# Last chunk of a routed feed-forward kernel: scatters in one run, eight result buffers, token tiles alternating with weights, one count of landed results

## The chip, the cores and the metric

One core of a Trainium2 chip runs the whole kernel. The metric is device time in microseconds (us), the median of three executions. A trace of one execution is read here. Engines are named as in the profile: PE (TensorE matmul), PEld (its weight load), DVE (VectorE), ACT (ScalarE), POOL (GpSimd), SP (SyncE, which here only issues DMAs; SPq is its queue).

## What is computed

The reference, cut to its core. `x` is 32 batches of 128 tokens by 128 features, in f32.

```python
kx = modulated_linear(x, s, k_aff_w, k_aff_b, k_w, k_b)            # scale, project, demodulate
A = softmax(einsum('bnhd,bnjd->bnhj', q, k) / sqrt(D))             # 16 heads against 16 heads, per token
out = modulated_linear(einsum('bnhj,bnjd->bnhd', A, v), s, ...)
logits = out @ Wr.T + br
topk_vals, topk_idx = top_k(logits, 2)                             # 2 of 8 experts per token
y = sum over e of cw[e] * (gelu(out @ W1[e].T + b1[e]) @ W2[e].T + b2[e])
z = layernorm(y + out) * ln_w + ln_b
return x + z
```

4,096 tokens with two picks each make 8,192 rows for the experts, which hold 128 by 512 and 512 by 128 weights.

## The kernel before

**Chunks.** The 32 batches go in C = 8 chunks of J = 4 batches. For each chunk PE, ACT and DVE make the attention output z (in `zrow`, each token twice, with its target row and its expert weight beside it) and the routing (`row_x`). POOL then scatters the chunk's rows by eight indirect DMAs (`scatter(c, t, j)`, L354, two picks by four batches) into `xs`, a DRAM array in which each expert's rows lie in tiles of 128. All eight count on the semaphore `scattered[c]`.

**Slots.** The tiles that are full after a chunk are worked off as slots. There are K = 71 slots at most; slots 49 to 70 (from `LATE` = 49) become known only with the last chunk, since it fills or closes their tiles. For slot n SP loads the token tile (`load_tokens`, `xg<-xs`, 65 KB, L249 to L257) and the expert's first weights (`load_weights`, 258 KB, L259 to L270). The weights go to seven buffers `w1b`, and for slots 49 to 63 to fifteen spare places in `pair` (7) and `prod` (8), which are free by then. PE transposes the tokens (`tokens_in(n)`, `pG<-ident,xg`, L814), multiplies up (`up`, L896) and down (`down`, L910, L912). In PE's program order the transpose of slot n+1 stands ahead of `up(n)`, and `down(n-1)` behind it, so a late token tile holds the slot before it too. ACT copies the transpose (L452), applies Gelu (L460) and writes the weighed result to one of NY = 4 buffers `yb` (`results`, L468), for which the result four slots earlier must have left. POOL scatters the result to the DRAM array `yd` by token (`results_out`, L360), counted on `y_out[n % 4]`.

**Order by hand.** Every engine's program is written out over places of eight per chunk. POOL's program for the last chunk stands in two lines of its loop: two scatters of token rows, then one result, and so on (L371 to L376). SP's program takes slots 0 to 48 as pairs of token tile and weights, then all fifteen weights of slots 49 to 63, then the token tiles (L284 to L292).

**The end.** `results_in(c)` (L272 to L278) reads a chunk's results back (`av<-yd`, 512 KB). For that SP must know how many slots the chunk needs: DVE works this out (`count_needed`, L697) as counts per buffer (`landed`), SP takes in sixteen of them (L297), and each read waits for four semaphores. With the reference's inputs and routing 67 slots hold rows. Chunks 0 to 4 need the first 59 slots, chunk 5 needs 60, chunk 6 needs 61, chunk 7 needs all 67. DVE adds up and takes statistics for chunks 0 to 6 (`total(c)`, L739 to L743); for chunk 7 PE sums (`sums`, L965, behind all slots in PE's order) and DVE only takes statistics. Then come the inverse deviations (two groups of four chunks), the scaling on ACT (L531), DVE's `finish` (L767, L770) and the stores.

Of the kernel before, what the change touches and what calls it, by code (L numbers as in the profile page):

```python
# [19 lines left out]
def adaln_ffn(nc, x, xt, heads, small, w1s, w2t, norm, b2, out):  # L20
# [10 lines left out]
    f32, i32, u32, bf16 = mybir.dt.float32, mybir.dt.int32, mybir.dt.uint32, mybir.dt.bfloat16  # L31
    ALU, ACT, AX = mybir.AluOpType, mybir.ActivationFunctionType, mybir.AxisListType

    N, B, F = x.shape
    S = heads.shape[0]
    E, Q = w2t.shape[1], w2t.shape[2]
# [3 lines left out]
    J = 4  # L40
    C = B // J
    R = H // 2 + 1
    TOP = 2
    K = TOP * J * C + E - 1
    LISTS = C + 1
    CAP = C * J
    OFFSET = E * (E - 1) // 2
    W = F + 2
    NX, NB, NY = 24, 7, 4
    PLACES, START = 8, 4  # L50
    P = 3
    FILL = 12
# [3 lines left out]
    FAR = 65536.0  # L56
# [16 lines left out]
    slot_at, q = {}, 0  # L73
    for n in range(K):
        q = max(q, (chunk_of(release[n]) + 2) * PLACES + START)
        slot_at[q] = n
        q += 1
    LAST = q
# [6 lines left out]
    with ExitStack() as ctx:  # L85
        def sb(name, shape, dt=f32):
            return ctx.enter_context(nc.sbuf_tensor(name, shape, dt))
# [20 lines left out]
        fill = sb("fill", [128, FILL, W])  # L108
# [27 lines left out]
        base = sb("base", [128, C, E])  # L136
# [9 lines left out]
        found = sb("found", [128, 2])  # L146
        slotno = sb("slotno", [128, LISTS, 2])
        slot_tab = sb("slot_tab", [128, LISTS, 2], i32)
        turn_of = sb("turn_of", [128, NY])
        last_row = sb("last_row", [128, C, E], i32)  # L150
        last_tile = sb("last_tile", [128, C, E], i32)
        needed = sb("needed", [128, C])
        through = sb("through", [128, C, NY], i32)
        rounds = sb("rounds", [128, C, NY], i32)
        landed = sb("landed", [128, C, NY], i32)

        W1B = FF + Q
        xg = sb("xg", [128, NX, W])
        yb = sb("yb", [128, NY, F])
        b2_sb = sb("b2_sb", [E, F])  # L160
        b2s = sb("b2s", [E, P, F], bf16)
        b2r = [sb(f"b2r{n}", [E, F]) for n in range(2)]
# [4 lines left out]
        late = [pair[:, n:n + W1B] for n in range(0, 4 * J * H * H - W1B + 1, W1B)]  # L167
        flat = prod[:, :, :, :].rearrange("p j r f -> p (j r f)")
        late += [flat[:, n:n + W1B] for n in range(0, J * R * F - W1B + 1, W1B)]
        LATE = next(n for n in range(K) if chunk_of(release[n]) == C - 1)  # L170
        assert K - LATE <= NB + len(late)

        def up_weights(n):

# [28 lines left out]
        def whole(c):  # L203
# [6 lines left out]
                 "dif_ready", "prob_ready", "av_ready", "o_ps", "oT_ready", "z_ps", "zT_ready", "zt_ps", "z_ready",  # L210
                 "lg_ps", "gap_ready", "th_ready", "picked_ready", "rank_ps", "placed", "aimed", "weighed",
                 "slots_ready", "xg_ps", "xgT_ready", "h_ps", "h_ready", "y_ps", "y_ready",
                 "res_in", "x_shifted", "needs_ready", "dev_ready", "scaled", "sum_ps", "fin_ready", "out_done", "dve_chain"]
        s = {n: sem(n) for n in names}
        xT_in = [sem(f"xT_in{n}") for n in range(2)]
        scattered = [sem(f"scattered{c}") for c in range(C)]
# [7 lines left out]
        with nc.Block() as block:  # L224
            @block.sync
            def _(sp):
# [32 lines left out]
                def load_weights(n):  # L259

                    p, r = home(n)
                    sp.wait_ge(s["slots_ready"], r + 1)
                    expert = sp.value_load(slot_tab[p:p + 1, r, 0:1])
                    weights, used = up_weights(n)
                    if used is None:
                        sp.wait_ge(s["s_ready"], C)
                        sp.wait_ge(s["av_ready"], C * J)
                    elif used >= 0:
                        sp.wait_ge(s["h_ready"], used + 1)
                    load(weights, w1s[bass.ds(expert * F, F), :], w1_in[n % NX])  # L270

                def results_in(c):  # L272

                    for u in range(NY):
                        if c in until:
                            sp.wait_ge(y_out[u], until[c][u])
                    rows = yd[c * 128 * J * TOP:(c + 1) * 128 * J * TOP, :]
                    load(yg[:, c], rows.rearrange("(p j t) f -> p j t f", j=J, t=TOP), y_in[c])  # L278

                def store(c):  # L280
                    sp.wait_ge(s["fin_ready"], c + 1)
                    load(out[:, c * J:c * J + J], res[:, c], s["out_done"])

                for n in range(LATE):  # L284
                    load_tokens(n)
                    load_weights(n)
                for n in range(LATE, LATE + len(late)):
                    load_weights(n)
                for n in range(LATE, K):
                    load_tokens(n)  # L290
                    if n >= LATE + len(late):
                        load_weights(n)  # L292
                sp.wait_ge(s["o_ps"], J * (C + 1))
                sp.wait_ge(s["needs_ready"], 1)
                until, done = {}, 0
                for c in (C // 2 - 1, C - 3, C - 2, C - 1):
                    until[done] = [sp.value_load(landed[0:1, c, u:u + 1], min_val=16,  # L297
                                                 max_val=16 * len(range(u, K, NY))) for u in range(NY)]
                    done = c + 1
                for c in range(C):  # L300
                    results_in(c)
                for c in range(C):
                    store(c)
                for u in range(NY):
# [4 lines left out]
            def _(pool):  # L309
# [12 lines left out]
                GP.iota(iota_e[:, :], [[1, E]], base=0, channel_multiplier=0, **exact)  # L322
                GP.iota(region[:, :], [[CAP * 128, E]], base=0, channel_multiplier=0, **exact)
                GP.iota(full[:, 0], [[CAP, E]], base=0, channel_multiplier=0)
                GP.iota(turn_of[:, :], [[-1, NY]], base=int(FAR) - OFFSET * CAP + NY - 1, channel_multiplier=0, **exact)
                target = zrow[:, :, :, F].bitcast(i32).rearrange("p (c j) t -> p c j t", j=J)
                for c in range(C):
                    GP.iota(target[:, c], [[TOP, J], [1, TOP]], base=c * 128 * J * TOP, channel_multiplier=J * TOP)
# [27 lines left out]
                def results_out(n):  # L356

                    pool.wait_ge(s["y_ready"], n + 1)
                    index = bass.IndirectOffsetOnAxis(ap=xg[:, n % NX, F:F + 1].bitcast(i32), axis=0)
                    GP.indirect_dma_start(yd, index, yb[:, n % NY, :], None, bounds_check=C * 128 * J * TOP - 1,  # L360
                                          oob_is_err=False).then_inc(y_out[n % NY], 16)

                def places(c, a, b):

# [1 line left out]
                        if q - 1 in slot_at:  # L366
                            results_out(slot_at[q - 1])

                for c in range(C + 1):
                    places(c, 0, 4)  # L370
                    for t in range(TOP):  # L371
                        for j in range(J):
                            if c:
                                scatter(c - 1, t, j)
                            if j % 2:
                                places(c, 4 + 2 * t + j // 2, 5 + 2 * t + j // 2)  # L376
                for q in range((C + 1) * PLACES, LAST + 1):
                    if q - 1 in slot_at:
                        results_out(slot_at[q - 1])

            @block.scalar
            def _(act):
# [155 lines left out]
            def _(dve):  # L538
# [158 lines left out]
                def count_needed():  # L697
# [16 lines left out]
                    link(V.tensor_tensor(out=slot_of[:, :, :], in0=slot_of[:, :, :], in1=last_tile[:, :, :],  # L714
                                         op=ALU.add))
                    link(V.tensor_reduce(out=needed[:, :], in_=slot_of[:, :, :], axis=AX.X, op=ALU.max))
                    link(V.tensor_tensor(out=through[:, :, :], in0=needed[:, :].unsqueeze(2).broadcast_to([128, C, NY]),
                                         in1=turn_of[:, :].unsqueeze(1).broadcast_to([128, C, NY]), op=ALU.add))
                    link(V.tensor_scalar(out=rounds[:, :, :], in0=through[:, :, :], scalar1=2, scalar2=None,
                                         op0=ALU.logical_shift_right))  # L720
                    V.tensor_scalar(out=landed[:, :, :], in0=rounds[:, :, :], scalar1=16.0, scalar2=None, op0=ALU.mult
                                    ).then_inc(s["needs_ready"], 1)

                def shift_residual(c):
                    if c == 0:
# [281 lines left out]
```

## Time and profile before

| | |
|---|---|
| median of 3 runs | 363.55 us (362.49 to 364.14) |
| time of the profiled execution | 363.55 us |
| its span, first to last instruction | 361.8 us |
| busy in the span: PE, DVE, ACT, POOL | 260.7, 274.0, 220.4, 172.0 us |
| mean granted TensorE clock | 0.904 of full speed |

The time holds 1.75 us that lie outside the span. Busy shares say little here, since each stage has its own limit; the start times of single instructions tell more.

### The profile page before, as it was taken

What the parts mean: (1) busy time and instruction counts of PE and PEld (TensorE: products, weight loads), DVE (VectorE), ACT (ScalarE), POOL (GpSimd) and SP (SyncE); (2) the same over time, 40 slices, a digit from 0 to 9 for tenths busy, and PEclk for the clock granted to TensorE, in tenths of its full rate; (3) what the DMA queues carried; (4) which work ended last, traced back from release to release, by engine and by line L of the source; (5) the groups of instructions that cost most, each with busy time, mean ns of one, the idle gap of its engine ahead of it and who ended that gap; (6) DMA issues with size and microseconds to landing.
All of it is one profiled execution on the core that took longest, in us unless ns stands there. A gap on an engine that the chain in (4) does not pass through costs nothing.

```text
span 361.8 us, 7177 instructions
## 1 busy us (share of the span) xinstructions
PE 260.7 (72%) x2028; PEld 234.8 (65%) x2028; DVE 274.0 (76%) x486; ACT 220.4 (61%) x649; POOL 172.0 (48%) x169
## 2 busy tenths in 40 slices
PE   4123941935947998898899899789996099999700
PEld 2003821924925897898798699789895099999400
DVE  2688999999999998998999899893295000009996
ACT  3433243245348679959968975964875068777762
POOL 6000006604803854785686487478577325455400
PEclk9999975776776999999999999989999589999965
DMA  6999997020057138414813731661489836538115
GB/s 225 403 420 417 409 411 330 31 66 22 31 152 178 61 79 218 117 39 125 218 57 86 194 119 51 184 170 38 125 226 277 296 86 170 166 133 326 60 52 179
DMA packets 35216, 62.86 MB, mean 174 GB/s; under 512 B 5389, under 2 KB 18911, under 8 KB 34923
## 3 DMA queue, kind: packets, MB, share of 16 engines
q1 hardware_dynamic: 29851, 52.11, 44.7%
q0 software_dynamic: 4320, 8.47, 6.9%
q10 hardware_dynamic: 1008, 1.84, 1.4%
q8 instruction: 18, 0.29, 0.4%
q14 instruction: 19, 0.16, 0.1%
HBM read 34.33 MB, written 28.52 MB: 174 GB/s over the span
## 4 chain that ended last, share of the span: by engine, by line
DVE 35%; PE 31%; ACT 11%; issue 9%; DMA 6%; POOL 4%; SPq 3%; ACTq 0%; POOLq 0%
PE pH L896 9%; DVE av L611 8%; PE pY L910 8%; DVE prod L575 5%; DVE SF L577 4%; PE pO L841 4%; PE pZ L841 4%; ACT h L460 2%; POOL xs L354 2%; DMA xg<-xs 2%; SPq L297 2%; POOL yd L360 2%; DVE kT L743 2%; DVE av L767 2%; ACT pair L427 1%
## 5 line engine op out<-in xcount | busy, mean ns | idle before, releaser
L354 POOL DMA_INDIRECT xs<-zrow,row_x x64 | 79.5, 1242 | 96.5 <-DVE zrow L642 77.9
L360 POOL DMA_INDIRECT yd<-yb,xg x71 | 86.6, 1220 | 72.2 <-ACT yb L468 55.1
L910 PE MATMUL pY<-w2T,h 128*128 x568 | 78.1, 282 | 8.4 <-ACT yb L468 5.3
L910 PEld LDWEIGHTS pY<-w2T,h 128*128 128x128 f32 x568 | 71.1, 197 | 10.7 <-issue 10.7
L460 ACT ACTIVATE h<-pH,w1b 128x128 f32<-128x128 f32 x224 | 64.5, 379 | 16.0 <-PE pH L896 15.9
L611 DVE TENSOR_TENSOR av<-pair 128x2048 f32<-128x2048 f32 x32 | 71.2, 2285 | 0.3
L896 PE MATMUL pH<-xgT,w1b 128*128 128x128 f32 x448 | 64.3, 289 | 1.8 <-issue 1.7
L896 PEld LDWEIGHTS pH<-xgT,w1b 128*128 128x128 f32 x448 | 57.8, 202 | 5.9 <-issue 5.5
L575 DVE TENSOR_TENSOR prod<-pX,pair 128x4608 f32<-128x4608 f32 x8 | 39.6, 4950 | 2.8 <-ACT pair L413 2.8
L739 DVE TENSOR_TENSOR av<-av 128x512 f32<-128x512 f32 x7 | 4.8, 679 | 48.6 <-DMA av<-yd 48.4
L841 PE MATMUL pO<-ident,av 128*128 128x128 f32 x256 | 35.2, 298 | 8.3 <-DVE av L611 8.3
L577 DVE TENSOR_REDUCE SF<-prod 128x576 f32<-128x4608 f32 x8 | 39.6, 4954 | 0.3
L841 PEld LDWEIGHTS pO<-ident,av 128*128 128x128 f32 x256 | 32.6, 156 | 9.3 <-issue 6.0
L814 PE MATMUL pG<-ident,xg 128*128 128x128 f32 x71 | 20.8, 293 | 17.0 <-DMA xg<-xs 12.6
L468 ACT ACTIVATE yb<-pY,xg 128x128 f32<-128x128 f32 x71 | 27.6, 388 | 8.8 <-PE pY L912 6.3
L841 PE MATMUL pZ<-ident,av 128*128 128x128 f32 x256 | 32.0, 280 | 0.0
L841 PEld LDWEIGHTS pZ<-ident,av 128*128 128x128 f32 x256 | 29.8, 146 | 0.1
L452 ACT COPY xgT<-pG 128x128 f32<-128x128 f32 x71 | 19.7, 277 | 10.1 <-PE pG L814 10.1
L814 PEld LDWEIGHTS pG<-ident,xg 128*128 128x128 f32 x71 | 10.2, 144 | 23.3 <-DMA xg<-xs 13.9
L432 ACT ACTIVATE oT<-pO,style 128x128 f32<-128x128 f32 x16 | 5.9, 368 | 28.6 <-PE pO L841 28.2
L824 PE MATMUL pX<-xT,small_sb 128*128 128x512 f32 x16 | 12.8, 892 | 11.4 <-DVE SF L577 11.2
L912 PE MATMUL pY<-b2p,ones_b 128*128 x71 | 15.7, 222 | 0.0
(157 smaller groups left out, 368.9 us busy)
## 6 DMA issues: line engine op xcount, KB each, us to landing
xs<-fill SPq DMA_DIRECT2D x21, 780.0 KB, 13.2
w1b<-in_w1s_dram SPq DMA_DIRECT2D x56, 258.0 KB, 3.1
xg<-xs SPq DMA_DIRECT2D x71, 65.0 KB, 2.5
av<-yd SPq DMA_DIRECT2D x8, 512.0 KB, 5.8
prod<-in_w1s_dram SPq DMA_DIRECT2D x8, 258.0 KB, 4.3
w2T<-in_w2t_dram SPq DMA_DIRECT2D x1, 2048.0 KB, 24.6
xall<-in_x_dram SPq DMA_DIRECT2D x1, 2048.0 KB, 28.5
out_dram<-av SPq DMA_DIRECT2D x8, 256.0 KB, 2.2
```

Source lines behind the costliest of these rows:

```text
L354: GP.indirect_dma_start(xs, index, zrow[:, c * J + j, t, :], None).then_inc(scattered[c], 16)
L360: GP.indirect_dma_start(yd, index, yb[:, n % NY, :], None, bounds_check=C * 128 * J * TOP - 1, oob_is_err=False).then_inc(y_out[n % NY], 16)
L452: A.copy(xgT[:, n % 2], pxg).then_inc(s["xgT_ready"], 1)
L460: last = A.activation(h[:, n % 2, q], pH[n % 2][:, 128 * q:128 * q + 128], ACT.Gelu, bias=weights[:, FF + q:FF + q + 1])
L468: A.activation(yb[:, n % NY], py, ACT.Copy, scale=xg[:, n % NX, F + 1:F + 2]).then_inc(s["y_ready"], 1)
L575: link(V.tensor_tensor(out=prod[:, :, :, :], in0=tiles(pX).unsqueeze(2).broadcast_to([128, J, R, F]), in1=window(c % 2, 0, J, R), op=ALU.m ...
L577: V.tensor_reduce(out=SF[:, :, 0, :, 0:R].rearrange("p j h s -> p j s h"), in_=prod[:, :, :, :].rearrange("p j r (h d) -> p j r h d", d=D) ...
L611: V.tensor_tensor(out=av[:, j].rearrange("p s (h d) -> p s h d", d=D), in0=p, in1=v, op=ALU.mult).then_inc(s["av_ready"], 1)
L814: return PE.transpose(dst, src, ident[0:n, 0:n])
L841: last = PE.matmul(tiles(pOZ[j % 2])[:, j], av[:, j, d], ident[:, :], start=d == 0, stop=d == H - 1, is_transpose=True)
L896: last = PE.matmul(pH[u][:, 128 * q:128 * q + 128], weights[:, 128 * q:128 * q + 128], xgT[:, u], start=True, stop=True)
L910: PE.matmul(py, h[:, u, q], w[:, bass.ds(expert * (Q * F) + q * F, F)], start=q == 0, stop=False)
```

## The change

NY goes from 4 to 8, and the result buffers now lie in `fill`, an array of zeros that is free once `xs` is filled. POOL issues the last chunk's eight token scatters in one run and the results of slots 40 onward behind them. From slot 49 on POOL also counts landed results in order: `confirm(n)` waits for slot n's own scatter and adds one to the semaphore `y_landed`; it stands behind the issue of slot n+1's scatter. SP issues three of the last weights, then token tiles and weights in turn, three slots of weights ahead; it takes in three slot counts after slot 57, and reads chunks 0 to 3 behind slot 66's loads, chunks 4 to 6 behind slot 68's token tile, and chunk 7 last. Each group of reads waits for `y_landed` alone. DVE works out two arrays fewer.

```diff
-    NX, NB, NY = 24, 7, 4
+    NX, NB, NY = 24, 7, 8
+    LEAD, AHEAD = 3, 67
...
-        yb = sb("yb", [128, NY, F])
+        yb = fill[:, :, :].rearrange("p r f -> p (r f)")[:, 0:NY * F].rearrange("p (n f) -> p n f", n=NY)
...
                 def results_in(c):
 
-                    for u in range(NY):
-                        if c in until:
-                            sp.wait_ge(y_out[u], until[c][u])
+                    if c in until:
+                        sp.wait_ge(s["y_landed"], until[c])
...
+                until = {}
+
+                def slots_needed():
+                    sp.wait_ge(s["o_ps"], J * (C + 1))
+                    sp.wait_ge(s["needs_ready"], 1)
+                    for c0, c in ((0, C // 2 - 1), (C // 2, C - 2), (C - 1, C - 1)):
+                        until[c0] = sp.value_load(through[0:1, c:c + 1], min_val=1, max_val=K)
+
                 for n in range(LATE):
                     load_tokens(n)
                     load_weights(n)
-                for n in range(LATE, LATE + len(late)):
+                for n in range(LATE, LATE + LEAD):
                     load_weights(n)
                 for n in range(LATE, K):
                     load_tokens(n)
-                    if n >= LATE + len(late):
-                        load_weights(n)
-                sp.wait_ge(s["o_ps"], J * (C + 1))
-                sp.wait_ge(s["needs_ready"], 1)
-                until, done = {}, 0
-                for c in (C // 2 - 1, C - 3, C - 2, C - 1):
-                    until[done] = [sp.value_load(landed[0:1, c, u:u + 1], min_val=16,
-                                                 max_val=16 * len(range(u, K, NY))) for u in range(NY)]
-                    done = c + 1
-                for c in range(C):
-                    results_in(c)
+                    if n + LEAD < K:
+                        load_weights(n + LEAD)
+                    if n == LATE + 8:
+                        slots_needed()
+                    if n == AHEAD - 1:
+                        for c in range(C // 2):
+                            results_in(c)
+                    if n == AHEAD + 1:
+                        for c in range(C // 2, C - 1):
+                            results_in(c)
+                results_in(C - 1)
...
+                    if n == LATE:
+                        for m in range(LATE - NY, LATE):
+                            pool.wait_ge(y_out[m % NY], 16 * (m // NY + 1))
+                        pool.sem_inc(s["y_landed"], LATE)
+                    elif n > LATE:
+                        confirm(n - 1)
+
+                def confirm(n):
+
+                    pool.wait_ge(y_out[n % NY], 16 * (n // NY + 1))
+                    pool.sem_inc(s["y_landed"], 1)
...
-                for c in range(C + 1):
+                for c in range(C):
...
-                for q in range((C + 1) * PLACES, LAST + 1):
-                    if q - 1 in slot_at:
-                        results_out(slot_at[q - 1])
+                places(C, 0, 4)
+                for t in range(TOP):
+                    for j in range(J):
+                        scatter(C - 1, t, j)
+                places(C, 4, LAST + 1 - C * PLACES)
+                confirm(K - 1)
```

On SP, where the last chunk's loads begin, the order of before is this (`pair` and `prod` are the spare places for weights, `xg` is a token tile, `scattered7` counts the last chunk's scatters). Twelve more weights of the same three rows stand where the dots are.

```order
L228 ISA [waits av_ready,s_ready]
L228 DMA pair<-in_w1s_dram 128x516
...
L263 TENSOR_LOAD slot_tab [waits slots_ready]
L228 ISA [waits av_ready,s_ready]
L228 DMA prod<-in_w1s_dram 128x516
L256 TENSOR_LOAD slot_tab [waits y_out1,scattered7,slots_ready]
L228 ISA
L228 DMA xg<-xs 128x130
```

The same place of the changed kernel, from the third of the weights on:

```order
L262 TENSOR_LOAD slot_tab [waits slots_ready]
L227 ISA [waits av_ready,s_ready]
L227 DMA pair<-in_w1s_dram 128x516
L255 TENSOR_LOAD slot_tab [waits y_out1,scattered7,slots_ready]
L227 ISA
L227 DMA xg<-xs 128x130
L262 TENSOR_LOAD slot_tab [waits slots_ready]
L227 ISA [waits av_ready,s_ready]
L227 DMA pair<-in_w1s_dram 128x516
```

The wait for the last chunk's scatters stood behind fifteen loads of weights and now stands behind three.

At the end of SP's program the changed kernel has the reads of the results (`av<-yd`) among the last loads:

```order
L227 DMA w1b<-in_w1s_dram 128x516
L227 DMA av<-yd 128x1024 [waits y_landed]
L227 DMA av<-yd 128x1024 x3
L255 TENSOR_LOAD slot_tab [waits y_out3,scattered7,slots_ready]
L227 ISA
L227 DMA xg<-xs 128x130
...
L227 DMA av<-yd 128x1024 [waits y_landed]
L227 DMA av<-yd 128x1024 x2
...
L227 DMA xg<-xs 128x130
L227 DMA av<-yd 128x1024 [waits y_landed]
```

Before, the eight reads stood behind all loads and behind sixteen loads of counts; now seven of them stand ahead of the last token tiles.

POOL's program of the last chunk, before, from the first of its token scatters (`xs<-zrow,row_x`) on:

```order
L354 DMA xs<-zrow,row_x 33664x130 [waits aimed,weighed,z_ready]
L354 DMA xs<-zrow,row_x 33664x130
L360 DMA yd<-yb,xg 8192x128 [waits y_ready]
L354 DMA xs<-zrow,row_x 33664x130 x2
L360 DMA yd<-yb,xg 8192x128 [waits y_ready]
L354 DMA xs<-zrow,row_x 33664x130 x2
L360 DMA yd<-yb,xg 8192x128 [waits y_ready]
L354 DMA xs<-zrow,row_x 33664x130 x2
L360 DMA yd<-yb,xg 8192x128 [waits y_ready] x28
```

And of the changed kernel (`fill` holds the result buffers):

```order
L359 DMA xs<-zrow,row_x 33664x130 [waits aimed,weighed,z_ready]
L359 DMA xs<-zrow,row_x 33664x130 x7
L365 DMA yd<-fill,xg 8192x128 [waits y_ready] x10
L365 DMA yd<-fill,xg 8192x128 [waits y_out6,y_out5,y_out7,y_out4,y_out0,y_out3,y_out1,y_out2,y_ready]
L365 DMA yd<-fill,xg 8192x128 [waits y_out1,y_ready]
L365 DMA yd<-fill,xg 8192x128 [waits y_out2,y_ready]
```

Three results moved from between the scatters to behind them, and from slot 50 on each result's scatter stands behind a wait for an earlier result to land.

## Rows read from the trace of the kernel before

**Rows 1.** First line of the profile's page.

```profile
span 361.8 us, 7177 instructions
```

**Rows 2.** Timeline of SP's queue, last chunk: start us, us, what is issued, count.

```profile
256.12 0.33 SPq L228 DMA_DIRECT2D xg<-xs  x1
...
271.43 6.16 SPq L228 DMA_DIRECT2D pair<-in_w1s_dram  x7
278.34 6.60 SPq L228 DMA_DIRECT2D prod<-in_w1s_dram  x8
285.52 14.33 SPq L228 DMA_DIRECT2D xg<-xs  x16
...
321.45 14.54 SPq L228 DMA_DIRECT2D av<-yd  x8
```

**Rows 3.** Timeline of POOL, last chunk, with idle time before each and releaser.

```profile
264.13 0.96 POOL L354 DMA_INDIRECT xs<-zrow,row_x  x1 [0.31 <-issue]
...
271.98 1.41 POOL L354 DMA_INDIRECT xs<-zrow,row_x  x1 [0.30 <-issue]
273.70 1.50 POOL L354 DMA_INDIRECT xs<-zrow,row_x  x1 [0.31 <-issue]
275.50 1.00 POOL L360 DMA_INDIRECT yd<-yb,xg  x1 [0.30 <-ACT yb L468]
...
278.06 0.96 POOL L354 DMA_INDIRECT xs<-zrow,row_x  x1 [0.30 <-issue]
...
334.35 1.01 POOL L360 DMA_INDIRECT yd<-yb,xg  x1 [0.82 <-ACT yb L468]
```

**Rows 4.** Timeline of PE: transposes of slots 49, 50, 67, 69, last slot, sums.

```profile
288.99 0.47 PE L814 MATMUL pG<-ident,xg 128*128 128x128 f32 x1 [12.16 <-DMA xg<-xs]
...
292.72 0.28 PE L814 MATMUL pG<-ident,xg 128*128 128x128 f32 x1
...
326.81 0.28 PE L814 MATMUL pG<-ident,xg 128*128 128x128 f32 x1
...
330.79 0.28 PE L814 MATMUL pG<-ident,xg 128*128 128x128 f32 x1
...
338.65 0.22 PE L912 MATMUL pY<-b2p,ones_b 128*128 x1
...
341.02 1.02 PE L965 MATMUL pX<-zrow,ident 128*128 128x512 f32 x2
```

**Rows 5.** Chain that ended last, in order of time: start us, us, what.

```profile
253.34 2.27 DMA xs<-zrow,row_x
257.93 4.25 DMA xg<-xs
...
321.45 3.71 DMA av<-yd
```

**Rows 6.** Landing of the one token tile issued between 256.0 and 256.4.

```profile
DMA to landing us min/median/max: 1.9/1.9/1.9
```

**Rows 7.** Stretches: busy us of each engine, granted clock, DMA share, GB/s.

```profile
279.00:281.00 2.00, 0.00 (x0) 0.00 (x0) 0.00 (x0) 0.37 (x1) 1.39 (x3) 1.00 0.98 343
...
289.00:290.00 1.00, 1.00 (x3) 0.74 (x4) 0.00 (x0) 0.27 (x1) 0.00 (x0) 0.50 0.30 67
...
323.00:333.00 10.00, 10.00 (x91) 9.85 (x91) 7.58 (x20) 7.64 (x31) 5.28 (x6) 1.00 0.97 386
```

**Rows 8.** Timeline of DVE: its eight shifts of the residual, its statistics of chunk 7.

```profile
271.87 4.95 DVE L727 TENSOR_TENSOR xall<-xall,norm_sb 128x512 f32<-128x512 f32 x8
...
344.40 0.87 DVE L743 BATCH_NORM_STATS2 kT<-pX 128x6 f32<-128x128 f32 x4
```

**Rows 9.** SP's loads of counts: duration ns min/median/max, first and last start.

```profile
L297 SPq TENSOR_LOAD <-landed x16: 261/270/328, 312.0 to 320.8; - x16
```

**Rows 10.** Timeline of ACT: the result of slot 46.

```profile
279.54 0.37 ACT L468 ACTIVATE yb<-pY,xg 128x128 f32<-128x128 f32 x1 [2.48 <-DMA yd<-yb,xg]
```

**Rows 11.** All token scatters (L354, x64), from POOL's start to landing.

```profile
DMA to landing us min/median/max: 2.3/3.2/5.4
```

More of the change, by code:

```diff
@@ L148, in adaln_ffn @@
         slot_tab = sb("slot_tab", [128, LISTS, 2], i32)
-        turn_of = sb("turn_of", [128, NY])
         last_row = sb("last_row", [128, C, E], i32)
@@ L152, in adaln_ffn @@
         needed = sb("needed", [128, C])
-        through = sb("through", [128, C, NY], i32)
-        rounds = sb("rounds", [128, C, NY], i32)
-        landed = sb("landed", [128, C, NY], i32)
+        through = sb("through", [128, C], i32)
         W1B = FF + Q
         xg = sb("xg", [128, NX, W])
-        yb = sb("yb", [128, NY, F])
+        yb = fill[:, :, :].rearrange("p r f -> p (r f)")[:, 0:NY * F].rearrange("p (n f) -> p n f", n=NY)
         b2_sb = sb("b2_sb", [E, F])
@@ L171, in adaln_ffn @@
         assert K - LATE <= NB + len(late)
+        assert TOP * J * (C - 1) + E - 1 <= AHEAD < K - 1
         def up_weights(n):
@@ L212, in adaln_ffn @@
                  "slots_ready", "xg_ps", "xgT_ready", "h_ps", "h_ready", "y_ps", "y_ready",
-                 "res_in", "x_shifted", "needs_ready", "dev_ready", "scaled", "sum_ps", "fin_ready", "out_done", "dve_chain"]
+                 "res_in", "x_shifted", "y_landed", "needs_ready", "dev_ready", "scaled", "sum_ps", "fin_ready", "out_done", "dve_chain"]
         s = {n: sem(n) for n in names}
@@ L324, in _ @@
                 GP.iota(full[:, 0], [[CAP, E]], base=0, channel_multiplier=0)
-                GP.iota(turn_of[:, :], [[-1, NY]], base=int(FAR) - OFFSET * CAP + NY - 1, channel_multiplier=0, **exact)
                 target = zrow[:, :, :, F].bitcast(i32).rearrange("p (c j) t -> p c j t", j=J)
@@ L716, in count_needed @@
                     link(V.tensor_reduce(out=needed[:, :], in_=slot_of[:, :, :], axis=AX.X, op=ALU.max))
[L717 to L722, printed above, removed]
+                    V.tensor_scalar(out=through[:, :], in0=needed[:, :], scalar1=FAR - OFFSET * CAP, scalar2=None,
+                                    op0=ALU.add).then_inc(s["needs_ready"], 1)
                 def shift_residual(c):
```

## Prediction

> **What bounds the kernel now.** I read the chain that ended last, then the timelines of SP, POOL, PE and DVE around the last chunk, since the change touches nothing earlier that anyone waits for: the larger NY takes away ACT's wait for a result buffer, and that wait occurs once, at slot 46 [rows 10]. All that follows is made against the profiled execution, span 361.8 [rows 1] and 1.75 outside it, 363.55 in all, which is also the median of the runs.
>
> Three places matter. First, PE stands still for 12.2 us before the transpose of slot 49 at 288.99, for its token tile [rows 4]. The tile was issued at 285.52, as SP's queue was handing out fifteen loads of weights from 271.43 to then [rows 2]; the scatters it also needs were issued by 278.06 + 0.96 [rows 3]. So SP's order costs more than POOL's. Second, from 312.0 to 320.8 SP starts sixteen loads of counts [rows 9], and only at 321.45 come the reads of the results [rows 2]. Third, the first read lands 3.71 later [rows 5], and DVE then works nearly without a gap: statistics of chunk 7 at 344.40 [rows 8], 19.2 after the first read landed, and 17.4 from there to the end of the span. The sums that those statistics need end at 342.04 [rows 4], so there DVE has 2.4 to spare. The end moves with the later of two things: the first read, and the last read with PE's sums.
>
> **The token scatters in one run.** The first stays at 264.13, with 0.96 and 0.31 idle for each undisturbed one [rows 3]. Seven steps of 1.27 give 273.0. Those of 271.98 and 273.70 took 1.41 and 1.50 [rows 3], under DVE's eight additions from 271.87 on [rows 8]. In the new order the last two fall there as well, so I take 0.45 for one and 0.54 for the last: start 273.4, end 274.9. A scatter of 0.96 landed 2.27 after its start [rows 5], 1.31 after its end, and SP issued the tile 0.51 after that, at 256.12 [rows 2, 5]. So slot 49's tile is issued at 276.8 instead of 285.52. SP's three weights, from 271.43 at about 0.9 each, are out of the way by 274.2. The chapter "Who interferes with whom" of the Trainium skill's page "SBUF — State Buffer" infers that an addition of two SBUF operands on VectorE leaves descriptor generation on GpSimd alone. By it the sum would be 1.0 us shorter; the two rows speak against it here, and I go by them.
>
> **Feed of the slots.** The first tile of the chunk before landed 1.9 after issue [rows 6], the second 4.25 [rows 5]. One weights load costs SP (6.60 - 0.33)/7 = 0.90 and one token tile (14.33 - 0.33)/15 = 0.93 [rows 2], so a pair is 1.83. The first tile lands at 278.7; the second, issued at 278.6, lands after 1.9 to 4.25, I take 3.1, between the two: 281.7. PE's period per slot is (330.79 - 292.72)/19 = 2.00 [rows 4]. That gives a line of transposes that starts as if at 279.7 and goes on in steps of 2.0. SP is faster than PE by 0.17 a slot, so tiles stay ahead until the reads. The clock helps too: it was still granted at 1.00 in 279:281, with PE idle since about 276.8, and at 0.50 after the long wait [rows 7]. Slot 49 to slot 50 took 3.73 then [rows 4] against 2.00; with an idle time of 2 to 3 us I expect the high level throughout. Slot 67's transpose would come at 279.7 + 18 x 2.0 = 315.8 instead of 326.81 [rows 4], 11.0 earlier.
>
> **The first reads.** Slot 66's tile goes out after 17 pairs, 31.1, and three loads of counts at 0.59 ((320.8 - 312.0)/15 [rows 9]), 1.8, so at 309.7; its companion weights at 310.6, the first read at 311.0 instead of 321.45. It waits for 59 landed results. POOL scattered slot 67's result at 334.35 [rows 3], so slot 58's some 18 earlier at 316.3; 11.0 sooner is 305.3. From start to landing I take 4.0: slot 42's scatter started at 275.50 [rows 3], and ACT, waiting for it, went on at 279.54 [rows 10]. That is 309.3, and costs nothing at 311.0. The read lands 3.71 later [rows 5] plus 0.7 for the 258 KB just ahead of it at 386 GB/s [rows 7]: 315.4. DVE starts 9.8 earlier than before (325.16).
>
> **What the reads do to the tiles.** This is the new collision. Reads of 524,288 bytes at 386 GB/s [rows 7] follow each other by 1.36 in SP's queue, so four have landed at 319.5. Slot 67's tile stands behind them and lands at 319.7, where PE wants it at 315.8: 3.9 lost. Reads 4 to 6 come behind slot 68's tile (slot 60 has landed by about 313) and make slot 69's late as well: 319.7 + 0.9 (weights and tile of 70 and 68) + 3 x 1.36 + 0.2 = 324.9, where PE wants it at 323.7: 1.2 lost. PE ends 8.1 after that transpose (330.79 to 338.87 [rows 4]), at 333.0, 5.9 earlier than before instead of 11.
>
> **The last read.** It waits for 67 results, and the count of slot 66 comes only behind the issue of slot 67's scatter. That started 3.56 after slot 69's transpose (334.35 against 330.79 [rows 3, 4]): 328.5, issued 329.4, read 7 at 329.6. From the last read's issue (321.45 + 14.54 - 0.32 = 335.67 [rows 2]) to the end of the sums (342.04 [rows 4]) it is 6.4: 336.0. DVE wants them at 315.4 + 19.2 = 334.6 and waits 1.4. Statistics of chunk 7 come at 336.0 instead of 344.40 [rows 8]: 8.4 gained.
>
> **At no cost:** DVE's two arrays fewer and POOL's missing iota stand beside waits. The results of slots 40 to 42 leave POOL up to 9 us later; eight buffers cover that, as slot 48's result is the first that needs slot 40's buffer, at about 284, and slot 40's scatter starts at 275.2. With four buffers it would hold ACT.
>
> **Sum.** 363.55 - 8.4 = 355.15; I say 355.1.
>
> **Rivals.**
> *The tiles are not held by the reads.* Then PE loses nothing, the last read lands in time, and DVE alone sets the end: 9.8 gained, 353.7, and down to 351.5 if the run of scatters takes no additions' time (1.0) and SP's first read has no weights ahead (0.7) and count loads are quicker. For it: tiles and reads might share the DMA engines instead of standing behind one another. Against: the rate of 386 GB/s with DMA engines 0.97 busy [rows 7] leaves no room.
>
> *SP or the landings are slower.* Weights at (6.16 - 0.33)/6 = 0.97 [rows 2] make the first read 1.2 later. Results that land in 5.4, the longest of the token scatters [rows 11], while reads pass, make POOL's period (5.4 + 0.3)/2 = 2.85 for eight slots, 6.8 late, of which PE's 5.1 of stalls hide most: 1.7 more. Together 2.9: 358.0. The Trainium skill's page "DMA: Bandwidth & Descriptors", "Queues, rings and completion order", speaks for this one: a semaphore increment lands only after every earlier write of that DMA engine, across its queues, so a result's landing waits for reads under way. No row shows a landing amid the reads.
>
> *Slower than before: POOL's new wait becomes the pace.* A result's scatter cannot start before the one two slots back has landed, so the period is (L + 0.3)/2 for a landing of L. It is below PE's 2.0 for L under 3.7. At L = 4.0 it is 2.15, 2.6 late over 17 slots, half of which the stalls above would hide. Slot 49's result starts at 334.35 - 36 - 11 = 287.35. At L = 5.4 for all slots slot 66's starts at 335.8, lands at 341.2, the sums end at 347.7: 3.3 slower, 366.9. It decides from 287.35 + 17(L + 0.3)/2 + L + 6.5 = 344.4, so L = 5.05. For it: 5.4 occurs [rows 11]. Against: the median is 3.2, and 4.0 came while the DMA engines were nearly full [rows 7, 10].
>
> *It does not do what it says.* If the tile waited for the scatters and not for SP, the reorder on SP would give nothing. But last scatter's end of 279.0 + 1.3 is 280.3, 5 before the issue; gain of the front part alone 3 to 4, and the reads still come earlier. That would be about 360.
>
> **Chances.** Forecast (354 to 356.5) 0.42; tiles not held (below 354) 0.25; slower feed or landings, or little effect (356.5 to 361.7) 0.23; within 0.5%, which is about what a measurement of this kernel can tell from no change, 0.04; slower 0.06. Faster by more than 0.5%: 0.90. The range 351.5 to 358.5 takes in the bounds of the first rivals and leaves some 0.18 outside.
>
> **What would show it.** Right: token scatters x8 in one run ending near 275, PE idle 2 to 4 us before slot 49's transpose, clock 1.00 in that stretch; the first read near 311; two gaps on PE of about 4 and 1 for token tiles at slots 67 and 69; the last read near 329.6, and a wait of DVE or PE for it. Wrong: POOL periods above 2.0 from slot 50 on with a wait on its own scatters; SP waiting at its first read; no gap at slot 67; a second clock drop.

## The result: faster, by less than half of the forecast

The changed kernel takes 360.57 us (median of 13) against 363.96 (13 of before, from 361.7 to 364.55): ratio 0.9898, 95% interval 0.9876 to 0.9921, so 3.7 us faster where 8.4 were forecast, and outside the range of 351.5 to 358.5. An execution more than 1.5% above the fastest of its kernel, as three of the changed kernel are here (362.91 to 363.58), is left out of the ratios but counted in the medians; with these three the medians differ by 3.4. The profiled execution took 358.8, with a span of 357.0: 4.8 faster than the one of before, near the lower end of its own executions.

SP's queue in the last chunk, where [rows 2] stood before (start us, us, what is issued):

```profile
270.68 2.15 SPq L227 DMA_DIRECT2D pair<-in_w1s_dram  x3
277.64 0.33 SPq L227 DMA_DIRECT2D xg<-xs  x1
...
293.39 0.33 SPq L227 DMA_DIRECT2D prod<-in_w1s_dram  x1
296.40 0.34 SPq L227 DMA_DIRECT2D xg<-xs  x1
...
311.37 0.94 SPq L227 DMA_DIRECT2D xg<-xs  x1
312.89 0.33 SPq L227 DMA_DIRECT2D w1b<-in_w1s_dram  x1
313.27 1.87 SPq L227 DMA_DIRECT2D av<-yd  x4
315.71 0.34 SPq L227 DMA_DIRECT2D xg<-xs  x1
...
317.86 1.53 SPq L227 DMA_DIRECT2D av<-yd  x3
...
332.98 0.33 SPq L227 DMA_DIRECT2D av<-yd  x1
```

Slot 49's tile goes out at 277.64 instead of 285.52, the first read at 313.27 instead of 321.45, slot 67's tile right behind four reads, the last read at 332.98 instead of 335.67. The jump from 293.39 to 296.40 is the three loads of counts. PE's transposes of slots 49, 50, 51, 67, 68, 69 and its sums, beside [rows 4]:

```profile
279.77 0.33 PE L829 MATMUL pG<-ident,xg 128*128 128x128 f32 x1 [3.60 <-DMA xg<-xs]
...
282.88 0.42 PE L829 MATMUL pG<-ident,xg 128*128 128x128 f32 x1
...
285.82 0.28 PE L829 MATMUL pG<-ident,xg 128*128 128x128 f32 x1
...
322.26 0.33 PE L829 MATMUL pG<-ident,xg 128*128 128x128 f32 x1 [3.98 <-DMA xg<-xs]
...
326.16 0.28 PE L829 MATMUL pG<-ident,xg 128*128 128x128 f32 x1
...
328.11 0.28 PE L829 MATMUL pG<-ident,xg 128*128 128x128 f32 x1
...
336.50 1.96 PE L980 MATMUL pX<-av,ident 128*128 128x512 f32 x4 [0.38 <-DMA av<-yd]
...
338.30 1.02 PE L980 MATMUL pX<-zrow,ident 128*128 128x512 f32 x2
```

The wait before slot 49 fell from 12.16 to 3.60, and a new one of 3.98 stands before slot 67. Behind both, slots take 3.1, 2.9 and 3.9 instead of 2.0. In the stretches of the same execution (columns as in [rows 7]: PE, PEld, DVE, ACT, POOL busy, granted clock, DMA share, GB/s) the clock still reads 1.00 in the five us that hold the first wait, and is at its low level of 1.2 GHz for more than half of the time behind it and for nearly all of it behind the second:

```profile
275.00:280.00 5.00, 1.40 (x12) 1.07 (x11) 0.09 (x1) 1.40 (x5) 3.78 (x5) 1.00 0.41 110
...
280.00:283.00 3.00, 2.77 (x19) 2.65 (x19) 0.00 (x0) 1.41 (x5) 2.39 (x3) 0.76 0.79 241
283.00:286.00 3.00, 3.00 (x21) 2.99 (x21) 0.00 (x0) 1.48 (x6) 1.09 (x2) 0.68 0.77 197
...
323.00:326.00 3.00, 3.00 (x16) 3.00 (x16) 2.90 (x8) 1.14 (x4) 1.09 (x1) 0.52 1.03 407
```

POOL: first and last token scatter of the run, then the results of slots 50, 52, 61, 62, 63, 64, beside [rows 3]:

```profile
263.26 0.96 POOL L359 DMA_INDIRECT xs<-zrow,row_x  x1 [0.30 <-issue]
...
272.56 1.50 POOL L359 DMA_INDIRECT xs<-zrow,row_x  x1 [0.30 <-issue]
...
292.48 0.98 POOL L365 DMA_INDIRECT yd<-fill,xg  x1 [1.99 <-ACT fill L487]
...
296.21 0.98 POOL L365 DMA_INDIRECT yd<-fill,xg  x1 [1.44 <-DMA yd<-fill,xg]
...
314.69 0.98 POOL L365 DMA_INDIRECT yd<-fill,xg  x1 [1.82 <-DMA yd<-fill,xg]
315.97 0.98 POOL L365 DMA_INDIRECT yd<-fill,xg  x1 [0.30 <-issue]
321.41 1.18 POOL L365 DMA_INDIRECT yd<-fill,xg  x1 [4.46 <-DMA yd<-fill,xg]
322.90 1.19 POOL L365 DMA_INDIRECT yd<-fill,xg  x1 [0.30 <-issue]
```

A result's scatter waits for the one two slots back to land. From start to start that is 296.21 - 292.48 = 3.7 for slot 50, and 321.41 - 314.69 = 6.7 for slot 61, with the reads under way. Such a distance holds more than the landing: the trace has slot 50's result landed 2.9 after its start and slot 61's 5.9, and some 0.8 goes until POOL starts the next. DVE, its first and last wait in the end, beside [rows 8]:

```profile
318.10 0.69 DVE L754 TENSOR_TENSOR av<-av 128x512 f32<-128x512 f32 x1 [43.01 <-DMA av<-yd]
...
339.36 0.89 DVE L758 BATCH_NORM_STATS2 kT<-pX 128x6 f32<-128x128 f32 x4 [2.29 <-PE pX L980]
```

DVE starts 7.1 us earlier than before (325.16), but waits 2.29 for the sums, and chunk 7's statistics come at 339.36 instead of 344.40: 5.0 gained of the 8.4.

### The profile page after: what moved, and what is told of

Same layout as the page of the kernel before. It is cut to its first block, busy times and chain, and to the rows that moved or that the text cites. A ratio compares the mean times of both kernels' runs of the same rounds, so it can differ in the third digit from the quotient of the medians.

```text
span 357.0 us, 7151 instructions
## 1 busy us (share of the span) xinstructions
PE 262.8 (74%) x2028; PEld 235.7 (66%) x2028; DVE 273.2 (77%) x484; ACT 221.0 (62%) x649; POOL 170.5 (48%) x168
## 4 chain that ended last, share of the span: by engine, by line
PE 35%; DVE 31%; ACT 12%; issue 9%; DMA 8%; SPq 3%; POOL 2%; ACTq 0%; POOLq 0%
PE pH L911 9%; PE pY L925 8%; DVE av L630 8%; DVE prod L594 5%; PE pO L856 5%; PE pZ L856 5%; DVE SF L596 4%; DMA yd<-fill,xg 3%; ACT h L479 3%; DMA xg<-xs 2%; SPq L227 2%; DVE av L782 2%; ACT pair L446 1%; POOL xs L359 1%; ACT L479 1%
## 5 line engine op out<-in xcount | busy, mean ns | idle before, releaser
L365 POOL DMA_INDIRECT yd<-fill,xg x71 | 85.5, 1204 | 70.6 <-ACT fill L487 32.4
L911 PEld LDWEIGHTS pH<-xgT,w1b 128*128 128x128 f32 x448 | 57.0, 199 | 7.0 <-issue 6.6
L487 ACT ACTIVATE fill<-pY,xg 128x128 f32<-128x128 f32 x71 | 27.6, 389 | 6.2 <-PE pY L927 6.2
L451 ACT ACTIVATE oT<-pZ,style 128x128 f32<-128x128 f32 x16 | 5.9, 368 | 16.2 <-PE pZ L856 16.1
## 6 DMA issues: line engine op xcount, KB each, us to landing
out_dram<-av SPq DMA_DIRECT2D x8, 256.0 KB, 2.2
```

Source lines behind the costliest of these rows:

```text
L487: A.activation(yb[:, n % NY], py, ACT.Copy, scale=xg[:, n % NX, F + 1:F + 2]).then_inc(s["y_ready"], 1)
L911: last = PE.matmul(pH[u][:, 128 * q:128 * q + 128], weights[:, 128 * q:128 * q + 128], xgT[:, u], start=True, stop=True)
```

## The experiments

Theory A at the start: the reads ahead of slot 67's tile hold it, and the clock falls behind each wait. Rival B: POOL's wait on its own landings paces the end. Each kernel is compared with before on its own chip.

**Once more.** The changed kernel unedited.

> The changed kernel once more, unedited, for a second profile and for the spread of its times. Theory A (the profiled execution of 358.8 is typical of the cause: reads ahead of slot 67's token tile hold it, PE falls to the low clock after each of its two waits): the same two PE waits of 3.5 to 4 us, before the transposes of slots 49 and 67, with low clock behind both, and a time of 358 to 361. Rival B (a wait of POOL on the landing of its own results varies and costs the rest): in a slower execution POOL's waits on its own scatters sum to more than the 20 us of the first profile and the last result read by chunk 7 starts later against PE's slot than 329.9 - 322.3 = 7.6 us after slot 67's transpose.

359.84 us, ratio 0.9871 (0.9836 to 0.9906). Its profiled execution took 361.5. POOL's first token scatter, PE's transposes of slots 49 and 67, DVE's statistics of chunk 7:

```profile
266.71 0.96 POOL L359 DMA_INDIRECT xs<-zrow,row_x  x1 [0.30 <-issue]
...
281.25 0.33 PE L829 MATMUL pG<-ident,xg 128*128 128x128 f32 x1 [2.39 <-DMA xg<-xs]
...
324.22 0.47 PE L829 MATMUL pG<-ident,xg 128*128 128x128 f32 x1 [3.55 <-DMA xg<-xs]
...
342.08 0.89 DVE L758 BATCH_NORM_STATS2 kT<-pX 128x6 f32<-128x128 f32 x4 [3.68 <-PE pX L980]
```

Both waits and both slow stretches are there again, as A had it. For B the signs are mixed: POOL's waits for its own results sum to 17.9 us, less than the 20.1 of the first profile, but slot 66's result starts 8.5 after slot 67's transpose instead of 7.6. The scatters begin 3.4 later than in the first profile, the tile goes out 1.7 later (279.33), and this stays to the end. In the kernel before, such a delay is hidden: there slot 49's tile waited for SP's fifteen weights, 5 us longer than for the scatters. That would explain why the executions of the changed kernel lie as far apart as 357.0 and 363.6, where those of before lay between 361.7 and 364.6; two profiles are no proof of it.

**Reads spread among the loads.**

```diff
-                    if n == AHEAD - 1:
-                        for c in range(C // 2):
-                            results_in(c)
-                    if n == AHEAD + 1:
-                        for c in range(C // 2, C - 1):
-                            results_in(c)
-                results_in(C - 1)
+                    if n >= AHEAD - 1 and n < K - 1:
+                        results_in(n - AHEAD + 1)
+                for c in range(C // 2, C):
+                    results_in(c)
```

> Of the changed kernel only the place of the reads moves: reads 0 to 3 one each behind the loads of slots 66, 67, 68 and 69 instead of four behind slot 66's, reads 4 to 7 behind all loads. Theory A (four reads in SP's queue hold slot 67's tile, and the wait costs the clock): at most one read stands ahead of a tile, PE's wait before slot 67 falls from 4.0 to under 1.5 us, the clock stays up, the sums end 3 us or more earlier than 339.3, DVE then bounds the end; 2 to 3.5 us faster than the changed kernel, near 357. Rival B (POOL's waits for landings pace the end): the gap goes but the last read hardly moves, within 1 us.

361.24 us, ratio 0.9937 (0.9908 to 0.9966), not faster than the changed kernel. PE's transposes of slots 67 and 68 and its sums, then POOL at slots 63 to 65:

```profile
318.42 0.28 PE L826 MATMUL pG<-ident,xg 128*128 128x128 f32 x1
...
321.23 0.33 PE L826 MATMUL pG<-ident,xg 128*128 128x128 f32 x1 [0.64 <-DMA xg<-xs]
...
337.00 3.63 PE L977 MATMUL pX<-av,ident 128*128 128x512 f32 x4 [5.39 <-DMA av<-yd]
```

```profile
321.83 1.22 POOL L362 DMA_INDIRECT yd<-fill,xg  x1 [3.68 <-ACT fill L484]
323.52 1.02 POOL L362 DMA_INDIRECT yd<-fill,xg  x1 [0.47 <-issue]
329.48 0.98 POOL L362 DMA_INDIRECT yd<-fill,xg  x1 [4.93 <-DMA yd<-fill,xg]
```

The first half of A holds: with one read ahead of it slot 67's tile landed after 2.8 us instead of 6.5 and held nothing, and slot 68's, with two reads ahead, held PE for 0.64. But the gain is gone by the end. From the start of slot 63's result until POOL could go on it took 7.7 (321.83 to 329.48), and the last read went out at 333.43, no earlier than the 332.98 of the first profile, as B had it: the sums waited 5.39.

**Reads behind all loads.** As above, with only this behind the loop:

```diff
+                for c in range(C):
+                    results_in(c)
```

> Of the changed kernel only the place of the reads moves: all eight behind all loads. Theory A: no wait of PE at slot 67 at all, but the first read goes out some 4.5 us later (four token tiles and one weights load, 313.3 to about 317.5), DVE starts 3.6 later than in the changed kernel's profile and alone bounds the end: about 1.5 us slower than its profiled execution, that is 360.3, equal to the changed kernel's median. Rival B (landings bound the end): slower than that if results land late while PE is not held, or the same as the changed kernel within 0.5.

359.39 us, ratio 0.9872 (0.9851 to 0.9894), the same as the changed kernel within what can be told. There is no wait at slot 67. DVE starts at 320.13 and works without a wait to chunk 7's statistics at 338.95; PE's sums, which waited 4.80 for the last read, end just then, so both bound the end. A and B allowed this time alike, so it does not separate them. The reads' place among the loads, part of the change, brings nothing in this form.

**SP's old order of loads** in the changed kernel: fifteen weights, then the tiles, then counts and reads.

```diff
-                for n in range(LATE, LATE + LEAD):
+                for n in range(LATE, LATE + len(late)):
                     load_weights(n)
                 for n in range(LATE, K):
                     load_tokens(n)
-                    if n + LEAD < K:
-                        load_weights(n + LEAD)
...
+                    if n >= LATE + len(late):
+                        load_weights(n)
+                slots_needed()
+                for c in range(C):
+                    results_in(c)
```

> The changed kernel with SP's old order of loads: fifteen weights first, then token tiles, three counts and the reads at the end. POOL's run of scatters, eight result buffers and the single count stay. Theory (the gain at the front comes from SP's order, not from the run of scatters): PE waits for slot 49 until 288 to 289 as before; the first read goes out at about 319 instead of 321.4, as thirteen loads of counts are gone but 59 landed results are needed; 1 to 2 us faster than before, about 362. Rival (the run of scatters brings the tile forward by itself): the transpose of slot 49 at 285 or earlier and 5 us gained.

369.9 us, ratio 1.0123 (1.0093 to 1.0153), slower than before. Slot 49's tile goes out at 286.08, so the run of scatters alone moves nothing, as expected; but the slowdown was not. The first read goes out at 321.06, as late as before, since it waits for slot 58's result (317.72, landed 3.3 later): with thirteen loads of counts fewer it is the landing that holds it. POOL at slots 61, 62, 64 and PE's sums:

```profile
323.14 0.98 POOL L359 DMA_INDIRECT yd<-fill,xg  x1 [0.30 <-issue]
328.74 0.98 POOL L359 DMA_INDIRECT yd<-fill,xg  x1 [4.61 <-DMA yd<-fill,xg]
...
336.50 0.98 POOL L359 DMA_INDIRECT yd<-fill,xg  x1 [5.00 <-DMA yd<-fill,xg]
```

```profile
346.37 3.75 PE L974 MATMUL pX<-av,ident 128*128 128x512 f32 x4 [7.69 <-DMA av<-yd]
```

From the start of slot 62's result to that of slot 64's it took 7.8 (328.74 to 336.50). This gave theory C, a sharper B: amid the reads it takes 6 to 8 us from a result's start until POOL has seen it landed, and a POOL that must see it before it goes on falls behind.

**Late counting.** POOL counts slot n-3 behind slot n, and catches up behind slot 67.

```diff
-                    elif n > LATE:
+                    elif LATE + 3 <= n < AHEAD:
+                        confirm(n - 3)
+                    elif n == AHEAD:
+                        for m in range(n - 3, n):
+                            confirm(m)
+                    elif n > AHEAD:
                         confirm(n - 1)
```

> The changed kernel, but POOL counts the landing of slot n-3 behind the issue of slot n instead of slot n-1 (catching up behind slot 67). Theory C (new: a landing amid the reads takes 6 to 8 us, and POOL, which must see slot n-1 landed before it issues slot n+1, falls behind): POOL's waits on its own scatters nearly vanish between slots 63 and 66, the sums end 1 to 3 us earlier than in the changed kernel's two profiles (339.3 and 342.1), and the time is 1 to 3 us under the changed kernel's 360. Theory A (only the held token tile and the clock): no change, since in the first profile slot 66's result left POOL without a wait.

359.31 us, ratio 0.9889 (0.9855 to 0.9923): against the changed kernel's 0.9898 and 0.9871 no gain, as A had it, where C had expected 1 to 3 us. C's price is not paid here, because PE's wait for slot 67's tile gives POOL the time to catch up: slot 67's result starts 9.4 after slot 67's transpose with late counting (330.58 and 321.20) and 9.3 in the first profile without it (331.60 and 322.26).

**Late counting with the old order of loads**, the same edit on the kernel of 369.9:

> SP's old order of loads with late counting. With the count behind the next scatter this order took 369.9, six more than before. Theory C: all of that is POOL's wait amid the reads; with late counting DVE's start near 324.8 bounds, 363 to 364, no different from before, and the sums no longer wait 7.7 for the last read. Rival: the slowdown comes from eight buffers in the filling array or from the run of scatters: it stays at 369 to 370.

363.99 us, ratio 1.0025 (1.0002 to 1.0049). PE's sums:

```profile
338.27 1.96 PE L979 MATMUL pX<-av,ident 128*128 128x512 f32 x4 [0.67 <-DMA av<-yd]
```

The wait of 7.69 is 0.67, and 1.0% of the time went with it. This shows C for the old order of loads: the prompt count costs that 1.0%, and eight buffers and the run of scatters cost at most 0.5%.

**Late counting with spread reads.**

> Late counting together with the reads spread among the loads. Theory C: spreading alone took PE's wait before slot 67 from 4.0 to 0.6 us and gained nothing, as the sums then waited 5.4 for the last read; with POOL free of the wait that goes, DVE starts at about 317.5 and bounds the end: statistics of chunk 7 near 338, span near 355, time near 357, the best so far. Theory A: as the spread reads alone, 361.

357.67 us, ratio 0.9855 (0.9815 to 0.9895), against 0.9937 for the spread reads alone. PE's sums and DVE's waits at chunks 0, 1 and 7:

```profile
333.72 1.96 PE L982 MATMUL pX<-av,ident 128*128 128x512 f32 x4 [1.73 <-DMA av<-yd]
```

```profile
318.23 0.69 DVE L756 TENSOR_TENSOR av<-av 128x512 f32<-128x512 f32 x1 [42.96 <-DMA av<-yd]
...
321.40 0.69 DVE L756 TENSOR_TENSOR av<-av 128x512 f32<-128x512 f32 x1 [0.84 <-DMA av<-yd]
...
338.03 0.87 DVE L760 BATCH_NORM_STATS2 kT<-pX 128x6 f32<-128x128 f32 x4
```

The 0.6 that this expectation puts before slot 67 is slot 68's wait. DVE no longer waits at chunk 7. With spread reads the late counting gains clearly, and without them it gains nothing: held tile and held POOL cover each other. Against the changed kernel itself both together give 0.6 to 1.6 us by the ratios, which is within the intervals.

**PE kept busy in its waits.** Fourteen matmuls that nobody uses ahead of the transposes of slots 49 and 67:

```diff
+                    if n in (LATE, AHEAD):
+                        pe.wait_ge(s["s_ready"], C)
+                        for _ in range(14):
+                            PE.matmul(pX[:, 0:128], ident[:, :], ident[:, :], start=True, stop=True)
```

> The changed kernel with fourteen extra matmuls (3.1 us at the high clock, into a PSUM bank that is free then) ahead of the transposes of slots 49 and 67, where PE waits. They compute nothing that is used. Theory (the low clock after each wait of 3.6 to 4 us costs 1 to 2.3 us of PE's time): granted clock stays 1.00 through the stretch behind both transposes, slot 49's to slot 50's transpose takes 2.0 to 2.3 instead of 3.3, and the time falls by 0 to 1.5 us, since in front SP's queue paces the reads and only the second place lies on the path. Rival: the clock falls whatever PE does.

359.57 us, ratio 0.9902 (0.9864 to 0.994). The front stretch and the second place:

```profile
283.00:286.00 3.00, 3.00 (x29) 2.92 (x28) 0.00 (x0) 2.43 (x11) 1.91 (x2) 1.00 0.87 219
...
323.00:326.00 3.00, 3.00 (x19) 2.94 (x19) 2.69 (x16) 1.67 (x6) 0.98 (x1) 0.61 0.40 140
```

In front the clock stays at 1.00 and slot 49 to 50 takes 1.95 (279.57 to 281.52), so the low clock does come from PE's wait. The ratio shows no gain from it: the end followed the second place, where DVE waited 4.60 for the sums. At slot 67 the wait outlasted the extra work (1.90 left), the clock still fell, and what it costs there stays unmeasured.

**Counts early**, in the changed kernel:

```diff
                 for n in range(LATE, LATE + LEAD):
                     load_weights(n)
+                slots_needed()
...
-                    if n == LATE + 8:
-                        slots_needed()
```

> The changed kernel with SP's three loads of counts moved from behind slot 57's loads to ahead of slot 49's token tile, where SP waits some 3 us for the scatters anyway. Theory (SP's queue paces the way to the first read; the loads cost it about 2.0 us there, 293.39 to 296.40 against 0.9 for a plain step): the first read goes out 1 to 2 us earlier, near 311.5 against 313.3 and 315.4, then by its own wait for 59 landed results; DVE starts 1.5 earlier, yet the end follows the last read and the held tile, which move with it: 1 to 2 us under the changed kernel, 358 to 359. Rival: the 59th landing is as late as SP, nothing gained.

360.69 us, ratio 0.9924 (0.9898 to 0.9951): no gain, where 1 to 2 us had been expected. Its profiled execution, at 356.7 the fastest of its ten, has the first read at 309.81 and DVE's start at 315.16, but DVE then waits 3.22 at chunk 7: an earlier first read alone only makes that wait longer.

**All together**: counts early, spread reads, prompt counts up to slot 59's issue and late ones from 62 on; and the same with LEAD = 5.

> Counts early, reads spread among the loads, and late counting of landings from slot 60 on. If the three causes add (SP's queue to the first read, tiles held behind reads, POOL held by landings amid the reads): DVE starts at 316 to 317 and works on without a long wait, span 353 to 354.5, time 355 to 356.5, the best. If only SP's queue counts: no better than counts_early.

> As combined, with five instead of three weights ahead of slot 49's tile, so that SP's queue is 1.8 us shorter behind it. Theory: SP no longer paces the first read but the 59th landing does (near 311.5); PE's first transpose comes up to 0.7 later for the weights ahead in the queue; within 0.5 us of combined either way, 354.5 to 356.5. Rival (SP's queue still paces): 1.5 us faster than combined.

357.25 us, ratio 0.9819 (0.9776 to 0.9863), and 358.01 us, ratio 0.9846 (0.9798 to 0.9894). The first is the best of all, though 355 to 356.5 had been expected. Its interval lies below that of the changed kernel's first measurement (0.9876 to 0.9921) and overlaps that of its second (0.9836 to 0.9906), and it is not told apart from spread reads with late counting. SP reaches the first read 3 to 4 us before the 59th landing is counted and waits, to 313.85 in the one profile and 314.91 in the other, so five weights ahead buy nothing.

**SP's alternation alone**, in the kernel before:

```diff
-                for n in range(LATE, LATE + len(late)):
+                for n in range(LATE, LATE + 3):
                     load_weights(n)
                 for n in range(LATE, K):
                     load_tokens(n)
-                    if n >= LATE + len(late):
-                        load_weights(n)
+                    if n + 3 < K:
+                        load_weights(n + 3)
```

> The kernel before with one part of the change: SP issues three weights, then token tiles and weights in turn. Four buffers, interleaved scatters, sixteen loads of counts and reads at the end stay. Theory: slot 49's tile goes out near 281 instead of 285.5 and PE restarts 5 us earlier, but SP now stands idle from 274 to 281 and so reaches the end of its loads near 318.5 and the first read near 328 instead of 321.4; DVE bounds the end, about 6 us slower than before, 368 to 370. Rival (PE's restart is what counts): 3 to 5 us faster.

369.72 us, ratio 1.0165 (1.0131 to 1.0198). SP's queue:

```profile
270.57 2.64 SPq L228 DMA_DIRECT2D pair<-in_w1s_dram  x3
279.43 0.33 SPq L228 DMA_DIRECT2D xg<-xs  x1
...
325.90 3.94 SPq L228 DMA_DIRECT2D av<-yd  x8
```

PE restarts at 281.36, 7.6 earlier than in [rows 4], and the kernel is slower, as SP stands idle from 273 to 279 and so reaches the reads 4.5 later. The part that frees PE costs time as long as the sixteen loads of counts and the reads stand behind all loads.

## Why the prediction was wrong, step by step

- **What bounds the kernel** held: the end followed the first read and the last read with the sums. Alternation alone freed PE and lost 1.65%.
- **The token scatters in one run.** Slot 49's tile was put at 276.8 and went out at 277.64 and 279.33. In the first profile the run started 0.87 earlier than forecast, but from the end of its last scatter (274.06) to the tile 3.6 passed where 1.8 had been put: the landing was undersized. In the second 2.3 passed, and the run had started 2.6 late. Missed was that this start is no longer hidden behind SP's weights. The last scatter took 1.50 in the first profile, as [rows 3] had it, and 0.95 in the second, both within DVE's eight additions. Of the twelve profiles with the scatters in one run six have the one and six the other. The Trainium skill's page "SBUF — State Buffer", "Who interferes with whom", infers that these additions leave descriptor generation alone. Six profiles agree with that for the last scatter and six do not, and what makes the difference stays open.
- **Feed of the slots.** The transpose of slot 49 at 279.77 fits the line from 279.7. "I expect the high level throughout" was wrong: the clock fell behind a wait of 3.60, and two slots took 3.1 and 2.9. In the experiment with extra matmuls the time gained nothing from keeping it up in front.
- **The first reads** went out at 313.27 instead of 311.0: 0.8 of that is from the tile's start, the rest from single steps of SP's queue of 0.9 where 0.33 is usual (299.12, 311.37) and from count loads.
- **What the reads do to the tiles.** The hold at slot 67 was forecast as 3.9 and came as 3.98 and 3.55; spreading the reads took it away and left 0.64 at slot 68. The second, of 1.2 at slot 69, did not come, as PE was slow by the clock just then: slot 67 to 68 took 3.9 instead of 2.0. The prediction had PE idle for 3.9 here and put the clock behind that wait at nothing, without a reason.
- **The last read** is the step that failed, in size: the sums end at 339.3 and 342.1 in the two profiles, not at 336.0. In the first, 2.5 of the 3.3 were there when slot 67's tile landed (322.2 against 319.7), mostly from the late first reads. The rest is the slow clock (1.9) less the missing second hold (1.2). The last read itself left at 332.98 with the landing of slot 66's result (329.88, landed 3.0 later), and not at 329.6.
- **The rival "SP or the landings are slower"** is where the result fell. Its slower SP came true (1.2 forecast; 2.3 with the tile's late start). Its landings amid the reads were put at 5.4 and were 5.9 and 5.4 at slots 61 and 63 of the first profile, so this price was about right; too small was the 0.3 it added until POOL starts again, measured as some 0.8. In the changed kernel itself this cost nothing that can be told, as late counting gained nothing; it cost 1.0% with the old order of loads and 0.8% with spread reads. The page "DMA: Bandwidth & Descriptors" of the Trainium skill, section "Queues, rings and completion order", has an increment land only after every earlier write of its DMA engine, across its queues. The traces agree: in the first profile results landed after 2.6 to 4.3 us beside the loads and after 4.6 to 5.9 amid the reads. The DMA engines were also full then (share 1.01 at 383 GB/s in 315 to 320), and no run separates the two reasons.
- **The budget.** Of the 8.4, the first profile kept 5.0 and the median 3.7. The 1.3 between the two is the spread between executions; the start of the scatters explains it in one pair of profiles, for the rest it stays open.

## What to carry to other kernels

When a stall is removed by issuing something earlier, look at what the stall used to hide: here it hid when the scatters began and how long results take to land. An engine that issues a stream should not wait for its own transfers just where large reads run on the same DMA engines; let it count some slots late. Two waits that cover each other can show no gain when either is removed (0.9937 and 0.9889 here, 0.9855 for both), so such pairs have to be tried together, and a part that frees the most visible stall can be slower alone.

## What the runs showed of the hardware

- In the first profile a 64 KB indirect scatter to DRAM landed 2.6 to 4.3 us after its start beside alternating loads, and 4.6 to 5.9 while 512 KB reads were under way on SP's queue. Until POOL, which waited for it, started again it was some 0.8 more: 3.3 to 4.8 beside loads, and 6.3 to 7.8 amid reads over three runs.
- A 65 KB tile issued right behind four 512 KB reads of the same queue landed after 6.5 us (315.71 to 322.2), behind one of them after 2.8.
- PE's clock fell to its low level behind waits of 3.6 and 4.0 us (0.68 in 283 to 286, 0.52 in 323 to 326), though it still read 1.00 in the 5 us that held the first wait; extra matmuls in that wait kept it at 1.00.
